# Reordering the software pipeline of an attention block across five engines: second norm partly on ScalarE, output product two steps behind

## The chip, the core and the metric

The kernel runs on one core of a Trainium2 chip. A core has TensorE (PE), VectorE (DVE), ScalarE (ACT), GpSimd (POOL) and SyncE (SP); each takes its own instructions in order and waits for the others by semaphores. The metric is the device time of one execution in microseconds.

## What is computed

One transformer block on 4 sequences of 1,024 tokens, 256 channels: a gated linear recurrence as attention, then a mixture of 8 experts (top 2, capacity bound), each behind a layer norm whose shift and scale come from a conditioning vector.

```python
h = _layernorm(x) * (1 + ca) + sa
q = h @ Wq.T;  v = h @ Wv.T                        # 256 x 256 each
state = scan(sigmoid(beta), v)                     # along the sequence
y = _layernorm(q * state) * ln_gamma + ln_beta
y = y * silu(h @ Wg.T)
x = x + ga * (y @ Wo.T)
h = _layernorm(x) * (1 + cb) + sb
x = x + gb * moe(h)                                # router logits, top 2 of 8 experts, two products each
```

## The kernel before

The attention part works on groups of 256 tokens (`TG` = 2 tiles of 128); there are 16 groups (`GROUPS`), four to a sequence. Every engine runs the same sweep of steps s (`sweep`, L332): in step s it works on several groups at different stages. Steps -2 to 3 and the last ones are written out, the middle ones are a loop of two steps a turn (even s with buffers r = 0, odd with r = 1). The order in a step is written by hand for each engine; `has(g)` drops blocks of groups that don't exist, `need` is a wait that protects a buffer.

Every matrix of float32 is split into a high and a low part, and each product (`product`, L322) is three matmuls per term: a projection of a group is 12 matmuls. The stages of group g, with their names:

- statistics of the input x on VectorE (`stats`, tiles st_x, mv_xy), two steps ahead; GpSimd makes -mean and the inverse root (`rstd`, L370: ve, nm, rs, nr). One `rstd` call of step s serves x of group s+2 and y of group s together, so it waits for both statistics
- ScalarE writes the normalised rows xn (L700); TensorE turns them into bank BX (L898); ScalarE applies the modulation (h32, L717) and makes hhi; VectorE makes hlo (L1185)
- TensorE projects value (V), query (Q) and gate (G); VectorE scans V into the state (L1141) and multiplies by Q (ysb, L1154); TensorE turns ysb into bank BY (L892), VectorE takes its statistics (st_y, mv_xy)
- ScalarE writes the normalised yn (L733), TensorE turns it into BN (L870), ScalarE applies ln_gamma and ln_beta (z, L692), VectorE multiplies by the gate (zg, L1148); ScalarE makes zghi (L707), VectorE zglo (L1169); TensorE makes the output product O (L917)
- VectorE adds x (x1, L1193) and takes statistics (st_h, mv_h); GpSimd normalises (xn2, L386), scales and shifts (L393, L399: h2, in `h2_rows`); TensorE turns h2 (BH, L924) and makes the router's logits (L885); SyncE stores x1 and h2

In steps 0 to 3 GpSimd also scales the output weights by ga for one sequence each, after its `rstd` for x and y (`scale_wo`, L526: wos, wolo), and ScalarE rounds them at the end of the same step (wohi, L743). In step 0 TensorE computes rows of the modulation (`mod_rows`, L834) and VectorE finishes them (L1063 to L1073). After the sweep come expert choice (`select` on the logits, the first part of it inside step 16), slot tables, and the expert products.

Order within a step s before, by engine, with the group in brackets:

- TensorE: V(s), BN(s-1), Q(s), router(s-3), BY(s), BX(s+1), G(s), O(s-1), BH(s-2)
- VectorE: state(s), zg(s-1), ysb(s), logits(s-3), st_x(s+2), zglo(s-1), st_y(s), hlo(s+1), x1 and st_h(s-1)
- ScalarE: z(s-1), xn(s+1), zghi(s-1), h32 and hhi(s+1), gate(s), yn(s), h2T(s-2), wohi(s)
- GpSimd: rstd h(s-2), xn2 and h2(s-2), rstd x(s+2) with y(s), scale_wo(s)

## Time and profile before

| | before |
|---|---|
| median of 3 runs | 668.2 us (668.0 to 672.2) |
| the profiled execution | 666.3 us, its span 664.6 us |
| busy: PE, DVE, ACT, POOL | 595.9, 459.2, 270.8, 395.2 us |
| PE over the whole span | 90% busy, mean granted clock 0.954 |
| chain that ended last | PE 64%, DVE 11%, POOL 9%, issue 9%, ACT 3% |

The chain of work that ended last is followed back from the end; "issue" is time in which nothing that the profile shows was waited for. In timelines each line is one instruction or a run of equal ones: start and duration in microseconds, engine, source line, operation, written tile <- read tiles, shape, count, and in brackets the idle time of the engine before it with what released it. The page's shares mix the attention sweep (up to about 210 us) with the expert products, in which TensorE is nearly always busy.

### The profile page before, as it was taken

The numbers are of one execution on the slowest core, as the hardware profiler recorded it, in microseconds if no ns is written. First come the engines' busy times: TensorE is split into PE (matmuls) and PEld (weight loads), VectorE is DVE, ScalarE is ACT, GpSimd is POOL, SyncE is SP. The second block draws the span as 40 slices with busy tenths as digits, with TensorE's granted clock in tenths as the row PEclk, the third lists the DMA queues.
The fourth block names the chain that finished last, engine by engine and source line by source line (L and its number), as shares of the span: only waits on it lengthen the run. The fifth ranks groups of instructions, "written<-read, shape, count | busy, mean of one in ns | idle before, by whom it ended". The sixth has DMA issues, their size and how long they took to land.

```text
span 664.6 us, 12419 instructions
## 1 busy us (share of the span) xinstructions
PE 595.9 (90%) x4086; PEld 552.6 (83%) x4086; DVE 459.2 (69%) x1059; ACT 270.8 (41%) x481; POOL 395.2 (59%) x462
## 2 busy tenths in 40 slices
PE   4877788888847978999999999999999999999994
PEld 2666788888845556998998998998998998999994
DVE  2775777777776814777877767987668877677653
ACT  4356565665541403543443423443415243433210
POOL 5278877877858447066565557666566754562223
PEclk9899999999976677999999999999999999999997
DMA  7469122122220127247347347557348455332213
GB/s 256 148 205 331 49 95 83 59 95 73 71 95 18 3 72 239 86 78 208 74 65 209 63 74 217 112 87 215 72 70 227 81 145 141 73 60 47 24 22 37
DMA packets 54298, 72.66 MB, mean 109 GB/s; under 512 B 9048, under 2 KB 45788, under 8 KB 53984
## 3 DMA queue, kind: packets, MB, share of 16 engines
q0 software_dynamic: 17488, 31.16, 24.4%
q1 hardware_dynamic: 35920, 39.16, 17.9%
q10 hardware_dynamic: 832, 1.58, 0.7%
q8 instruction: 35, 0.57, 0.4%
q14 instruction: 23, 0.19, 0.1%
HBM read 47.84 MB, written 24.04 MB: 108 GB/s over the span
## 4 chain that ended last, share of the span: by engine, by line
PE 64%; DVE 11%; POOL 9%; issue 9%; ACT 3%; DMA 2%; DVEq 1%; ACTq 0%; POOLq 0%; SPq 0%
PE psum L326 19%; PE psum L328 18%; PE psum L327 18%; PE psum L947 3%; PE psum L962 3%; PE psum L846 2%; POOL rs_xy L376 2%; DVE glo L1325 2%; DMA wraw<-attn_wT 1%; ACT z L692 1%; DVE W1lo L1308 1%; DVE st_y L351 1%; DVE ghi L1323 1%; DVE ysb L1154 1%; ACT yn L733 1%
## 5 line engine op out<-in xcount | busy, mean ns | idle before, releaser
L633 POOL DMA_INDIRECT out<-yb,scur x77 | 123.8, 1608 | 146.2 <-DVE yb L1297 134.5
L775 ACT ACTIVATE g<-psum,b1c 128x512 f32<-128x512 f32 (+2 forms) x168 | 101.7, 613 | 131.2 <-PE psum L328 127.3
L326 PE MATMUL psum<-W2hi,ghi 128*128 128x256 f32 (+1 forms) x536 | 151.9, 283 | 0.9 <-DVE yu L1293 0.9
L328 PE MATMUL psum<-W2hi,glo 128*128 128x256 f32 (+1 forms) x536 | 151.5, 283 | 0.0
L327 PE MATMUL psum<-W2lo,ghi 128*128 128x256 f32 (+1 forms) x536 | 151.2, 282 | 0.0
L326 PE MATMUL psum<-hThi,W1hi 128*128 128x512 f32 (+3 forms) x336 | 119.8, 356 | 2.9 <-issue 2.9
L328 PE MATMUL psum<-hThi,W1lo 128*128 128x512 f32 (+3 forms) x336 | 117.4, 349 | 0.0
L327 PE MATMUL psum<-hTlo,W1hi 128*128 128x512 f32 (+3 forms) x336 | 117.1, 348 | 0.0
L615 POOL DMA_INDIRECT xg<-token_rows,gcur x80 | 91.5, 1144 | 40.0 <-POOL gcur L608 21.8
L1325 DVE TENSOR_TENSOR glo<-g,ghi 128x512 fp32r<-128x512 f32 (+2 forms) x168 | 100.6, 599 | 5.8
L326 PEld LDWEIGHTS psum<-W2hi,ghi 128*128 128x128 f32 (+1 forms) x536 | 101.1, 189 | 1.8 <-DVE yu L1293 1.6
L327 PEld LDWEIGHTS psum<-W2lo,ghi 128*128 128x128 f32 (+1 forms) x536 | 101.3, 189 | 0.2
L328 PEld LDWEIGHTS psum<-W2hi,glo 128*128 128x128 f32 (+1 forms) x536 | 101.0, 188 | 0.0
L1323 DVE CAST ghi<-g 128x512 fp32r<-128x512 f32 (+2 forms) x168 | 66.2, 394 | 32.3 <-ACT g L775 30.5
L1293 DVE TENSOR_TENSOR yu<-psum,b2r 128x256 f32<-128x256 f32 x80 | 33.7, 422 | 69.4 <-PE psum L328 62.8
L326 PEld LDWEIGHTS psum<-hThi,W1hi 128*128 128x128 f32 x336 | 64.0, 190 | 8.3 <-issue 3.3
L328 PEld LDWEIGHTS psum<-hThi,W1lo 128*128 128x128 f32 x336 | 63.8, 190 | 5.3
L327 PEld LDWEIGHTS psum<-hTlo,W1hi 128*128 128x128 f32 x336 | 64.0, 191 | 4.7
L766 ACT ACTIVATE hThi<-psum 128x512 fp32r<-128x512 f32 (+2 forms) x48 | 22.0, 512 | 100.2 <-PE psum L962 76.8
L326 PE MATMUL psum<-hhi,whi 128*128 128x256 f32 x192 | 58.6, 305 | 2.2 <-issue 2.2
L327 PE MATMUL psum<-hlo,whi 128*128 128x256 f32 x192 | 54.7, 285 | 0.0
L328 PE MATMUL psum<-hhi,wlo 128*128 128x256 f32 x192 | 54.7, 285 | 0.0
(176 smaller groups left out, 1066.9 us busy)
## 6 DMA issues: line engine op xcount, KB each, us to landing
W1raw<-w SPq DMA_DIRECT2D x8, 1024.0 KB, 4.9
W2raw<-w SPq DMA_DIRECT2D x8, 1024.0 KB, 9.7
X<-x SPq DMA_DIRECT2D x16, 256.0 KB, 3.3
token_rows<-GB SPq DMA_DIRECT2D x16, 256.0 KB, 2.8
out<-x SPq DMA_DIRECT2D x16, 256.0 KB, 2.2
token_rows<-h SPq DMA_DIRECT2D x16, 256.0 KB, 2.6
out<-zeros SPq DMA_DIRECT2D x1, 1280.0 KB, 7.5
xg<-token_rows,gcur POOLq DMA_INDIRECT x80, 3.8
```

The lines of the kernel that those rows point to most:

```text
L326: eng.matmul(dst, lh, rh, start=(i == 0), stop=False)
L327: eng.matmul(dst, lh, rl, start=False, stop=False)
L328: mm = eng.matmul(dst, ll, rh, start=False, stop=(i == n - 1))
L615: pool.indirect_dma_start(out=xg[o][:, t, :], out_offset=None, in_=rows_dram, in_offset=bass.IndirectOffsetOnAxis(ap=gcur[o][:, t:t + 1].b ...
L633: pool.indirect_dma_start(out=out, out_offset=bass.IndirectOffsetOnAxis(ap=scur[:, t:t + 1].bitcast(U32), axis=0), in_=yb[:, t, :], in_off ...
L766: act.activation(hThi[:, k, at(o, c)], psum[:, 6 + k, 0:n], ACT.Copy).then_inc(s_thi, 1)
L775: act.activation(g32[m % NG][:, 0:n], psum[:, m % 4, 0:n], ACT.Gelu_apprx_tanh, bias=b1c[:, e, m:m + 1]).then_inc(s_gelu, 1)
L947: mm = pe.matmul(psum[:, 2, 0:2 * NC], ohlo[:, n, :, j], ohcp[:, n, :, :, j].rearrange("p a c -> p (a c)"), start=(n == 0 and j == 0), sto ...
L962: tr = pe.transpose(psum[:, 6 + k, i * P:(i + 1) * P], xg[o][:, t0 + i, k * P:(k + 1) * P], ident[:])
L1293: v.tensor_tensor(u[0:M, :], psum[0:M, 4 + (TILES_BEFORE[c] + i) % 2, 0:D], b2r[0:M, e, :], ALU.add).then_inc(s_yu, 1)
L1323: v.tensor_copy(ghi[:, m, at(o, c)], g32[m % NG][:, 0:n]).then_inc(s_ghi, 1)
L1325: v.tensor_tensor(glo[:, m, at(o, c)], g32[m % NG][:, 0:n], f32(ghi[:, m, at(o, c)]), ALU.subtract)\
```

## The change

The stages and their arithmetic stay; their order and the engine of one of them change. The drain of the sweep has one step more, and the written-out start two more (-2 to 5), so that the loop covers steps 6 to 13 and before 4 to 13. Order within a step after:

- TensorE: V(s), O(s-2), BX(s+1), Q(s), BN(s-1), G(s), BY(s), BH(s-3), router(s-4)
- VectorE: state(s), x1 and st_h(s-2), [step 0: modulation rows], ysb(s), hlo(s+1), zg(s-1), st_x(s+2), st_y(s), zglo(s-1), logits(s-4)
- ScalarE: xn(s+1), yn(s-1), h32 and hhi(s+1), z(s-1), gate(s), zghi(s-1), h2T(s-3), xn2(s-2), wohi(s)
- GpSimd: h2(s-3), rstd h(s-2), rstd x(s+2) with y(s), scale_wo(s)

xn2 moves from GpSimd to ScalarE (except for the last group, which VectorE normalises as before), and for that `rstd` makes nr for h too. The first part of `select` takes 24 tiles and before 26 (`TA`).

```diff
-            for s in range(-2, 4):
+            for s in range(-2, 6):
                 step(s, s % 2)
-            with eng.Fori(2, GROUPS // 2 - 1) as i:
+            with eng.Fori(3, GROUPS // 2 - 1) as i:
                 step(2 * i, 0)
                 step(2 * i + 1, 1)
-            for s in range(GROUPS - 2, GROUPS + 3):
+            for s in range(GROUPS - 2, GROUPS + 4):
                 step(s, s % 2)
...
             eng.tensor_tensor(rs, ve, neghalf[:, kinds], ALU.pow).then_inc(s_rs[n], 1)
-            if n == "xy":
-                eng.wait_ge(s_rs[n], done + 3)
-                eng.tensor_tensor(nrs[n][r][:, kinds], nm, rs, ALU.mult).then_inc(s_rs[n], 1)
-
-        def h2_rows(eng, g, q):
-
-            eng.wait_ge(s_rs["h"], 3 * g + 3)
+            eng.wait_ge(s_rs[n], done + 3)
+            eng.tensor_tensor(nrs[n][r][:, kinds], nm, rs, ALU.mult).then_inc(s_rs[n], 1)
+
+        def h2_normed(eng, g, q):
+
+            eng.wait_ge(s_rs["h"], 4 * g + 3)
             hold(eng)
             for t in range(TG):
                 eng.tensor_scalar(xn2[q][:, t, :], x1[q][:, t, :], of(nms, "h", q)[:, t:t + 1],
                                    of(rss, "h", q)[:, t:t + 1], ALU.add, ALU.mult).then_inc(s_xn2, 1)
+
+        def h2_rows(eng, g, q):
+
             if isinstance(g, int) and g == 0:
                 eng.wait_ge(s_mb, 16 * 2)
...
-                g, q = s - 2, r
-                if has(g):
-                    need(pool, s_h2, TG * (g - 1))
+                q = 1 - r
+                g = s - 3
+                if has(g) and not (isinstance(g, int) and g == GROUPS - 1):
+                    h2_rows(pool, g, q)
+                g = s - 2
+                if has(g):
+                    need(pool, s_xn2, TG * (g - 1))
                     pool.wait_ge(s_mv["h"], TG * g + TG)
                     hold(pool)
-                    rstd(pool, "h", q, slice(0, 1), 3 * g)
-                    if not (isinstance(g, int) and g == GROUPS - 1):
-                        h2_rows(pool, g, q)
-
+                    rstd(pool, "h", r, slice(0, 1), 4 * g)
```

ScalarE (the blocks stand in the order given above):

```diff
                                        scale=of(rss, "x", q)[:, t:t + 1]).then_inc(s_xn, 1)
                 g = s - 1
                 if has(g):
...
+                    act.wait_ge(s_rs["xy"], scaled_y(g))
+                    need(act, s_ynT, g - 1)
+                    for t in range(TG):
+                        act.activation(yn[q][:, t, :], bank(BY)[:, t, :], ACT.Identity,
+                                       bias=of(nrs, "y", q)[:, t:t + 1],
+                                       scale=of(rss, "y", q)[:, t:t + 1]).then_inc(s_yn, 1)
                 g = s + 1
                 if has(g):
                     b = g // GPB
                     act.wait_ge(s_h32, KD * (g + 1))
                     need(act, s_g, g - 1)
                     act.activation(hhi[q][:], h32[q][:], ACT.Copy).then_inc(s_hhi, 1)
+                g = s - 1
+                if has(g):
+                    act.wait_ge(s_ynT, g + 1)
+                    need(act, s_zg, g - 1)
+                    if isinstance(g, int) and g == 0:
+                        act.wait_ge(s_small, 16 * 5)
+                    for k in range(KD):
+                        act.activation(z[q][:, k, :], bank(BN)[:, k, :], ACT.Identity, bias=bcol[:, k:k + 1],
+                                       scale=gcol[:, k:k + 1]).then_inc(s_z, 1)
                 g = s
                 if has(g):
                     act.wait_ge(s_g, g + 1)
                     need(act, s_zg, g - 1)
                     act.activation(gate[r][:], bank(BG), ACT.Silu).then_inc(s_gate, 1)
...
+                g = s - 1
+                if has(g):
+                    act.wait_ge(s_zg, g + 1)
+                    need(act, s_o, g - 1)
+                    act.activation(zghi[q][:], zg[q][:], ACT.Copy).then_inc(s_zghi, 1)
+                g = s - 3
                 if has(g):
                     act.wait_ge(s_h2T, g + 1)
                     need(act, s_lg, g - 1)
...
+                    act.activation(h2T[q][:], bank(BH), ACT.Copy).then_inc(s_h2Ts, 1)
+                g = s - 2
+                if has(g) and not (isinstance(g, int) and g == GROUPS - 1):
+                    act.wait_ge(s_rs["h"], 4 * g + 4)
+                    need(act, s_h2, TG * (g - 1))
+                    hold(act)
+                    for t in range(TG):
+                        act.activation(xn2[r][:, t, :], x1[r][:, t, :], ACT.Identity,
+                                       bias=of(nrs, "h", r)[:, t:t + 1],
+                                       scale=of(rss, "h", r)[:, t:t + 1]).then_inc(s_xn2, 1)
```

TensorE:

```diff
                     pe.wait_ge(s_hlo, g + 1)
                     need(pe, s_state, KD * g)
                     project(1, g, r, s_v, bank(BV))
...
+                g = s - 2
                 if has(g):
                     b = g // GPB
                     pe.wait_ge(s_zghi, g + 1)
                         pe.wait_ge(s_wo, 3 * B)
                     for t in range(TG):
                         ts = slice(t * P, (t + 1) * P)
...
+                        product(pe, bank(BO)[:, t, :], [(zghi[r][:, k, ts], zglo[r][:, k, ts], wohi[:, b, k, :],
                                                          wolo[:, b, k, :]) for k in range(KD)],
                                 s_o if t == TG - 1 else None)
...
+                g = s + 1
+                if has(g):
+                    pe.wait_ge(s_xn, TG * (g + 1))
+                    need(pe, s_h32, KD * g)
+                    need(pe, s_lgs, g - 5)
+                    turn(bank(BX), xn[q], q).then_inc(s_xT, 1)
+                g = s
+                if has(g):
+                    need(pe, s_y, g)
+                    project(0, g, r, s_q, bank(BQ))
+                    if isinstance(g, int) and g == 0:
+                        mod_rows(BH, 2)
+                g = s - 1
+                if has(g):
+                    pe.wait_ge(s_yn, TG * (g + 1))
+                    need(pe, s_z, KD * g)
+                    turn(bank(BN), yn[q], q).then_inc(s_ynT, 1)
+                g = s
+                if has(g):
+                    need(pe, s_gate, g)
+                    project(2, g, r, s_g, bank(BG))
+                g = s
+                if has(g):
+                    pe.wait_ge(s_y, g + 1)
+                    need(pe, s_yn, TG * g)
+                    turn(bank(BY), ysb[r], r).then_inc(s_yT, 1)
+                g = s - 3
                 if has(g):
                     pe.wait_ge(s_h2, TG * (g + 1))
                     need(pe, s_h2Ts, g)
...
+                    turn(bank(BH), h2[q], q).then_inc(s_h2T, 1)
+                g = s - 4
+                if has(g):
+                    pe.wait_ge(s_h2Ts, g + 1)
+                    need(pe, s_lgs, g)
+
+                    pe.wait_ge(s_h32, KD * (min(g + 6, GROUPS) if isinstance(g, int) else g + 6))
+                    for t in range(TG):
+                        for k in range(KD):
+                            mm = pe.matmul(psum[:, BX, t * E:(t + 1) * E], h2T[r][:, k, t * P:(t + 1) * P], rw[:, k, :],
+                                           start=(k == 0), stop=(k == KD - 1))
+                    mm.then_inc(s_lg, 1)
```

VectorE:

```diff
+            def x_stats(g, r):
+
+                v.wait_ge(s_x[r], 16 * (g // 2 + 1))
+                stats(v, "x", g, r, [X[:, TG * g + t, :] for t in range(TG)])
+
             def step(s, r):
                 q = 1 - r

                 if isinstance(s, int) and s == GROUPS:
                     select(slice(0, TA), 0)
...
+                if isinstance(s, int) and s == GROUPS + 2:
+                    h2_normed(v, GROUPS - 1, q)
+                    h2_rows(v, GROUPS - 1, q)
                 g = s
                 if has(g):

                             init = state[:, k, bass.ds(at, 1)]
                         v.tensor_tensor_scan(state[:, k, r * GT:(r + 1) * GT], lamt[:, k, :], bank(BV)[:, k, :],
                                              init, ALU.mult, ALU.add).then_inc(s_state, 1)
...
+                g = s - 2
+                if has(g):
+                    v.wait_ge(s_o, g + 1)
+                    need(v, s_x1c[r], 16 * (g // 2))
+                    need(v, s_xn2, TG * (g - 1))
+                    v.tensor_tensor(x1[r][:], X[:, bass.ds(TG * g, TG), :], bank(BO), ALU.add).then_inc(s_x1, 1)
+                    v.wait_ge(s_x1, g + 1)
+                    stats(v, "h", g, r, [x1[r][:, t, :] for t in range(TG)])
+                if isinstance(s, int) and s == -1:
+                    x_stats(s + 2, r)
+                    mod_columns()
+                    attn_w_lo()
+                if isinstance(s, int) and s == 0:
+                    mod_rows(BH, 1)
                 g = s
                 if has(g):
                     v.wait_ge(s_q, g + 1)
                     v.wait_ge(s_state, KD * (g + 1))
                     need(v, s_yT, g - 1)
                     v.tensor_tensor(ysb[r][:], bank(BQ), state[:, :, r * GT:(r + 1) * GT], ALU.mult).then_inc(s_y, 1)
...
                 g = s + 1
                 if has(g):
                     v.wait_ge(s_hhi, g + 1)
                     mod_rows(BO, 0)
                 g = s - 1
                 if has(g):
...
+                    v.wait_ge(s_z, KD * (g + 1))
+                    v.wait_ge(s_gate, g + 1)
+                    need(v, s_zghi, g - 1)
+                    v.tensor_tensor(zg[q][:], z[q][:], gate[q][:], ALU.mult).then_inc(s_zg, 1)
+                g = s + 2
+                if has(g) and not (isinstance(s, int) and s == -1):
+                    x_stats(g, r)
+                g = s
+                if has(g):
+                    v.wait_ge(s_yT, g + 1)
+                    stats(v, "y", g, r, [bank(BY)[:, t, :] for t in range(TG)])
+                g = s - 1
+                if has(g):
+                    v.wait_ge(s_zghi, g + 1)
+                    need(v, s_o, g - 1)
+                    v.tensor_tensor(zglo[q][:], zg[q][:], f32(zghi[q][:]), ALU.subtract).then_inc(s_zglo, 1)
+                g = s - 4
+                if has(g):
+                    v.wait_ge(s_lg, g + 1)
+                    v.tensor_tensor(LG[:, bass.ds(TG * g, TG), :],
+                                    psum[:, BX, 0:TG * E].rearrange("p (t e) -> p t e", t=TG),
+                                    rb[:].unsqueeze(1).broadcast_to([P, TG, E]), ALU.add).then_inc(s_lgs, 1)
+                if isinstance(s, int) and s == GROUPS:
+                    select(slice(0, TA), 1)

             sweep(v, step)
+            v.wait_ge(s_rs["h"], 4 * GROUPS)

```

## Rows read from the trace of the kernel before

**Rows 1.** Timeline of step 7 into 8, all engines, in order of start
```profile
98.90 0.68 DVE L1154 TENSOR_TENSOR ysb<-psum,state 128x512 f32<-128x512 f32 x1
...
99.89 0.76 DVE L351 BATCH_NORM_STATS2 st_x<-X 128x6 f32 x2 [0.23 <-issue]
...
101.05 0.66 DVE L1169 TENSOR_TENSOR zglo<-zg,zghi 128x512 fp32r<-128x512 f32 x1
...
101.63 0.76 DVE L351 BATCH_NORM_STATS2 st_y<-psum 128x6 f32<-128x256 f32 x2
...
102.56 0.25 DVE L360 BATCH_NORM_AGGREGATE mv_xy<-st_y 128x2 f32<-128x6 f32 x2 [0.18 <-DVE st_y L351]
...
103.09 0.55 POOL L373 TENSOR_SCALAR ve_xy<-mv_xy 128x4 f32<-128x4 f32 x1
...
105.15 0.20 POOL L379 TENSOR_TENSOR nr_xy<-nm_xy,rs_xy 128x4 f32<-128x4 f32 x1
...
105.39 1.02 ACT L733 ACTIVATE yn<-psum,nr_xy,rs_xy 128x256 f32<-128x256 f32 x2 [2.18 <-POOL nr_xy L379]
...
106.54 0.65 PE L846 MATMUL psum<-ident,yn 128*128 128x128 f32 x4 [1.01 <-ACT yn L733]
...
106.95 0.36 PE L326 MATMUL psum<-hhi,whi 128*128 128x256 f32 x1
...
107.31 1.02 ACT L692 ACTIVATE z<-psum,bcol,gcol 128x256 f32<-128x256 f32 x2 [0.41 <-PE psum L846]
...
108.22 1.09 ACT L700 ACTIVATE xn<-X,nr_xy,rs_xy 128x256 f32 x2
...
108.46 0.69 DVE L1148 TENSOR_TENSOR zg<-z,gate 128x512 f32<-128x512 f32 x1 [0.27 <-ACT z L692]
...
108.46 0.96 PE L885 MATMUL psum<-rw,h2T 128*128 128x8 f32 x8
...
109.07 0.68 DVE L1154 TENSOR_TENSOR ysb<-psum,state 128x512 f32<-128x512 f32 x1
```
**Rows 2.** Line L1154 (ysb) in three windows: count, ns, first and last start
```profile
L1154 DVE TENSOR_TENSOR ysb<-psum,state x5: 678/684/692, 20.3 to 67.0; 128x512 f32<-128x512 f32 x5
...
L1154 DVE TENSOR_TENSOR ysb<-psum,state x9: 678/679/685, 88.9 to 169.3; 128x512 f32<-128x512 f32 x9
...
L1154 DVE TENSOR_TENSOR ysb<-psum,state x16: 678/681/692, 20.3 to 178.9; 128x512 f32<-128x512 f32 x16
```
**Rows 3.** Waits, 88.93 to 169.3 us: total us, times, longest
```profile
DVE zg L1148 <- ACT z L692: 4.1, 8, 0.7
...
DVE x L1193 <- PE psum L328: 3.7, 8, 0.5
```
**Rows 4.** Timeline, 73.5 to 78 us: a projection and the scan after it
```profile
73.77 0.36 PE L326 MATMUL psum<-hhi,whi 128*128 128x256 f32 x1
...
75.49 1.39 DVE L1141 TENSOR_TENSOR_SCAN state<-lamt,state,psum 128x256 f32<-128x256 f32 x2 [1.29 <-PE psum L328]
```
**Rows 5.** Timeline of step 0: modulation rows and scaled output weights
```profile
19.65 1.88 PE L834 MATMUL psum<-wm,sct 128*4 128x512 f32 x4
...
23.39 0.38 DVE L1063 COPY modraw<-psum 4x256 f32<-4x256 f32 x1
...
25.45 0.67 DVE L1185 TENSOR_TENSOR hlo<-h,hhi 128x512 fp32r<-128x512 f32 x1
...
26.15 1.41 POOL L533 TENSOR_TENSOR wos<-wraw,MB 128x256 f32<-128x256 f32 x2
...
27.59 0.63 ACT L743 ACTIVATE wohi<-wos 128x512 fp32r<-128x512 f32 x1 [0.35 <-POOL wos L533]
```
**Rows 6.** Windows: length, then PE, PEld, DVE, ACT, POOL busy, clock, DMA
```profile
24.00:26.00 2.00, 0.00 (x0) 0.00 (x0) 1.93 (x6) 0.85 (x2) 1.76 (x4) 1.00 0.16 55
...
26.00:28.00 2.00, 1.78 (x8) 1.81 (x9) 0.12 (x1) 1.43 (x3) 1.56 (x3) 0.54 0.03 6
...
46.00:48.00 2.00, 0.29 (x3) 0.09 (x1) 1.62 (x4) 0.00 (x0) 1.92 (x3) 1.00 0.93 311
```

More of the change, by code:

```diff
@@ L178, in adaln_block @@
         rss = {n: two(f"rs_{n}", [P, len(n), TG]) for n in ("xy", "h")}
-        nrs = {"xy": two("nr_xy", [P, 2, TG])}
+        nrs = {n: two(f"nr_{n}", [P, len(n), TG]) for n in ("xy", "h")}
         def of(tiles, n, r):
@@ L354, in stats @@
             if n == "h":
-                need(eng, s_rs["h"], 3 * (g - 1))
+                need(eng, s_rs["h"], 4 * (g - 1))
             else:
@@ L684, in step @@
                         act.activation(whi[:, w], wraw[:, w], ACT.Copy).then_inc(s_whi, 1)
-                g = s - 1
-                if has(g):
-                    act.wait_ge(s_ynT, g + 1)
-                    need(act, s_zg, g - 1)
-                    if isinstance(g, int) and g == 0:
-                        act.wait_ge(s_small, 16 * 5)
-                    for k in range(KD):
-                        act.activation(z[q][:, k, :], bank(BN)[:, k, :], ACT.Identity, bias=bcol[:, k:k + 1],
-                                       scale=gcol[:, k:k + 1]).then_inc(s_z, 1)
                 g = s + 1
@@ L704, in step @@
                 if has(g):
-                    act.wait_ge(s_zg, g + 1)
-                    need(act, s_o, g - 1)
-                    act.activation(zghi[q][:], zg[q][:], ACT.Copy).then_inc(s_zghi, 1)
+                    act.wait_ge(s_rs["xy"], scaled_y(g))
[4 more added lines that the diff above has]
+                                       scale=of(rss, "y", q)[:, t:t + 1]).then_inc(s_yn, 1)
                 g = s + 1
@@ L916, in step @@
                         ts = slice(t * P, (t + 1) * P)
-                        product(pe, bank(BO)[:, t, :], [(zghi[q][:, k, ts], zglo[q][:, k, ts], wohi[:, b, k, :],
+                        product(pe, bank(BO)[:, t, :], [(zghi[r][:, k, ts], zglo[r][:, k, ts], wohi[:, b, k, :],
                                                          wolo[:, b, k, :]) for k in range(KD)],
                                 s_o if t == TG - 1 else None)
-                g = s - 2
+                g = s + 1
[25 more added lines that the diff above has]
+                g = s - 3
                 if has(g):
@@ L923, in step @@
                     need(pe, s_h2Ts, g)
-                    turn(bank(BH), h2[r], r).then_inc(s_h2T, 1)
+                    turn(bank(BH), h2[q], q).then_inc(s_h2T, 1)
[9 more added lines that the diff above has]
+                    mm.then_inc(s_lg, 1)
             sweep(pe, step)
@@ L1154, in step @@
                     v.tensor_tensor(ysb[r][:], bank(BQ), state[:, :, r * GT:(r + 1) * GT], ALU.mult).then_inc(s_y, 1)
-                g = s - 3
-                if has(g):
-                    v.wait_ge(s_lg, g + 1)
-                    v.tensor_tensor(LG[:, bass.ds(TG * g, TG), :],
-                                    psum[:, BX, 0:TG * E].rearrange("p (t e) -> p t e", t=TG),
-                                    rb[:].unsqueeze(1).broadcast_to([P, TG, E]), ALU.add).then_inc(s_lgs, 1)
-                g = s + 2
-                if has(g):
-                    v.wait_ge(s_x[r], 16 * (g // 2 + 1))
-                    stats(v, "x", g, r, [X[:, TG * g + t, :] for t in range(TG)])
-                g = s - 1
-                if has(g):
-                    v.wait_ge(s_zghi, g + 1)
-                    need(v, s_o, g - 1)
-                    v.tensor_tensor(zglo[q][:], zg[q][:], f32(zghi[q][:]), ALU.subtract).then_inc(s_zglo, 1)
-                if isinstance(s, int) and s == GROUPS:
-                    select(slice(0, TA), 1)
-                g = s
-                if has(g):
-                    v.wait_ge(s_yT, g + 1)
-                    stats(v, "y", g, r, [bank(BY)[:, t, :] for t in range(TG)])
-                if isinstance(s, int) and s == 0:
-                    mod_rows(BH, 1)
-                if isinstance(s, int) and s == -1:
-                    mod_columns()
-                    attn_w_lo()
                 g = s + 1
@@ L1189, in step @@
                 if has(g):
-                    v.wait_ge(s_o, g + 1)
-                    need(v, s_x1c[q], 16 * (g // 2))
-                    need(v, s_xn2, TG * (g - 1))
-                    v.tensor_tensor(x1[q][:], X[:, bass.ds(TG * g, TG), :], bank(BO), ALU.add).then_inc(s_x1, 1)
-                    v.wait_ge(s_x1, g + 1)
-                    stats(v, "h", g, q, [x1[q][:, t, :] for t in range(TG)])
+                    v.wait_ge(s_z, KD * (g + 1))
[22 more added lines that the diff above has]
+                    select(slice(0, TA), 1)
             sweep(v, step)
+            v.wait_ge(s_rs["h"], 4 * GROUPS)
             for k in range(TOPK):
```

55 lines of the change are left out of this document (1 added, 54 removed).

## The prediction

> **What bounds the kernel now.** I read the page first: the chain that ended last is TensorE's for 64%, but in the expert products, which the change leaves alone. So only the sweep matters, and in it I asked which loop of dependencies sets the length of a step. The mark is the start of ysb: in the loop it comes 8 times in 88.9 to 169.3 us, 10.05 us a step [rows 2]. The timeline of one step shows the loop that closes on itself [rows 1]: ysb at 98.90, statistics of x, zglo, statistics of y, which end at 102.81 (102.56 + 0.25), GpSimd's rstd (ve at 103.09 to nr at 105.15), yn at 105.39, its turn at 106.54, z at 107.31, zg at 108.46, the next ysb at 109.07. Each is started by the one before. VectorE is the engine nearest to full: it loses 4.1 + 3.7 = 7.8 us in 8 steps to others (zg for z, x1 for TensorE) [rows 3]; without these it would take (80.4 - 7.8)/8 = 9.1 us a step, issue gaps and waits on itself included.
>
> **The new loop.** The change takes yn, BN and z off the way to ysb. But it puts another in their place. BX(s+1) now stands ahead of Q(s) on TensorE, xn(s+1) is what it turns, and xn(s+1) waits for the rstd of step s-1, which also waits for the statistics of y(s-1), thus for ysb(s-1). So: rstd, xn, BX, Q, and then two ways on. One is ysb, hlo, zg on VectorE; the other BN (behind Q), z, zg. Both meet in zg, which now stands ahead of both statistics. Counted from nr, by rows of the loop [rows 1, 4]:
>
> - nr to the first ScalarE instruction 0.24 (105.15 to 105.39); xn 1.09; to its turn 0.13 (106.41 to 106.54); the turn to the next product 0.41 (106.54 to 106.95). Q starts at 1.87.
> - Q takes 1.51 (106.95 to 108.46, 12 matmuls): BN at 3.38. Turn to z 0.77, z 1.02, to zg 0.13: zg at 5.30.
> - By the other way: a product's start to its reader on VectorE is 1.72 (73.77 to 75.49), so ysb at 3.59, hlo at 4.20, zg free to go at 4.81 (0.61 each, as zg to ysb). BN and z are later by 0.5.
> - zg 0.61, st_x 1.16 (99.89 to 101.05), st_y to its end 1.18 (101.63 to 102.81), to ve 0.28, ve to nr 2.06 (103.09 to 105.15): 10.59.
>
> The same addition for the loop of before (0.24 + 1.02 + 0.13 + 0.77 + 1.02 + 0.13 + 0.61, ysb to st_x 0.99, 1.16, zglo 0.58, 1.18, 0.28, 2.06) gives 10.17 where 10.05 is measured; I take the 0.12 off: 10.47, or 0.42 more a step. Eight steps: **+3.4 us**. If z is early enough to cost zg nothing, 0.49 less: 9.98, -0.6 us in eight. If an issue gap as ahead of st_x (0.23) comes on top, +1.8.
>
> What else moves lies beside this. xn2 costs ScalarE about 1.1 us a step (as xn, two instructions) at the end of its step, where it would otherwise wait for nr (2.18 before yn); GpSimd gains the like, but its rstd waits for y, not for GpSimd, so the gain is hidden. If that cover were gone (ScalarE late for xn), each step would grow by up to 1.1. O, two steps behind, has its operands (zglo) just after the statistics of y and runs while rstd is made; x1 and st_h fall into the same gap on VectorE. SyncE's stores keep their order: h2 of a group is queued ahead of x1 of the next, both come one step later, and x1 has its buffer for two steps. The one nr more for h costs GpSimd 0.20, beside.
>
> **The start.** Step 0: VectorE must finish the modulation rows before ysb(0). TensorE's part ran 19.65 to 21.53 with ysb beside it at 20.3; behind a turn more (0.4) it ends at 21.9. VectorE then takes 25.45 - 23.39 = 2.06: ysb(0) at 24.0, **+3.7** [rows 2, 5]. On from there: hlo, two statistics and rstd, 0.61 + 0.61 + 1.16 + 1.18 + 0.28 + 2.06, less 0.35 as the step is written out (the last written-out step took 9.6, 178.9 - 169.3, against 10.05 in the loop [rows 2]; a part of that is a smaller rstd) gives nr(0) at 29.5. Now wohi(s), the last instruction of ScalarE's step, stands ahead of xn(s+2), and it waits for wos, which GpSimd makes after nr: 0.20 + 1.44 + 0.63 instead of 0.24, 2.0 us on the loop in each of steps 0 to 3 [rows 5]. Before, yn went first and only z came behind it. xn at 31.8, turn, Q, ysb(1) at 31.8 + 1.09 + 0.13 + 0.41 + 1.72 = 35.2.
>
> TensorE has then been idle for over 5 us. Before, idle from about 24 to 26 was followed by a granted clock of 0.54 (between 1.2 and 2.4 GHz), 8 matmuls in 1.78 us, 0.22 each where the row of Q has 0.126: 12 of them cost 1.2 more [rows 1, 6]. So ysb(1) at 36.4. The stretch 46 to 48, nearly as idle, kept the full clock [rows 6], so the same idleness decides nothing by itself. The Trainium skill's page "TensorE: Matmul & The Clock Gate", section "HAM oscillation — how this bites in real kernels", has it that waits between batches can throttle the engine anew before every batch. By that rule steps 2 to 4 would each pay too, and the sum would be 3.6 higher; I keep to the rows, with one such payment.
>
> Steps 2 to 4 take 10.47 - 0.35 + 2.0 = 12.1 each: ysb(4) at 72.7, before 67.0. There the old kernel had long steps too ((67.0 - 20.3)/4 = 11.7 on average), from GpSimd's queue with xn2 and wolo in it; that part of the change is real, and the new loop eats it. Steps 5 and 6 are written out, 10.1 each: ysb(6) at 92.9 against 88.9, **+4.0**. Then the loop, +3.4.
>
> **The end.** Step 15 has no xn, so Q(15) doesn't wait for rstd: TensorE's own work from Q(14) is three more products, turns and the router before O(13) and Q(15), and VectorE's x1 and st_h come last, about 8.6 us after ysb(14) where it was 9.6: **-1.0**. From ysb(15) on the chain (statistics, yn, z, zg, zghi, zglo, O, x1, h2, turn, router, `select`) is the same; the extra step puts router(14) behind BH(15), under a microsecond, and 8 tiles are left to select and not 6. I take 0 (-0.5 to +1.5).
>
> Sum: 4.0 + 3.4 - 1.0 + 0 = +6.4 on the profiled execution's 666.3 us, 672.7; the median of the runs is 1.9 above that execution, so 674.6. The 0.35 is the coarsest term, with about 0.1 a step in it for six written-out steps; I say **674 us**.
>
> **The rivals.**
> - *z keeps up.* zg goes straight after hlo. 13 steps by 0.5 less: 668, no change. For it: zg's lead over need is only 0.5, and the order of turns and waits on ScalarE (hhi, then z) could shift. Against: Q and BN are back to back on TensorE, and nothing lets BN begin sooner. Chance 0.25.
> - *Clock falls in steps 2 to 4.* There TensorE has two gaps a step in the new loop: about 1.8 us before zglo lets O go, and 3.3 before BX. Three times 1.2 to 1.5: 678 to 679, slower. Chance 0.18.
> - *Faster.* xn doesn't end last in ten of the steps, and the sweep settles at VectorE's own 9.1 us: 10 x 1.3 less, 661; with the early steps as well, 652. It decides if nr comes before TensorE has done O(s-1), which needs the time from ysb to nr to be 1.3 us shorter than the rows add up to. What speaks for it: GpSimd and VectorE are relieved of some of their waits, x1 (3.7) and zg (4.1) [rows 3]. Against: the loop above is made of instructions whose lengths don't change. Chance 0.12.
> - *The forecast,* 670 to 678: 0.45.
>
> **How the numbers follow.** About 1% (6.7 us) is what a measurement of this kernel can tell from no change. The forecast's own spread lies around +0.9%, so it gives 0.24 to within 1% and 0.21 to slower. The first rival gives 0.23 and 0.02, the clock 0.18 to slower, the faster one 0.11 and 0.01. Together faster 0.11, within 1% 0.48, slower 0.41. The range leaves out the faster rival's far part and the worst sums of clock and issue gaps: 663 to 681.
>
> **What would show it.** In the profile after: TensorE idle ahead of BX's turn in every loop step, released by ScalarE's xn, and ScalarE's xn by GpSimd's nr; zg waiting for z by 0.3 to 0.5; no wait of TensorE for yn. ysb at 24 in step 0, some 36 in step 1, 12 us apart up to step 4, 10.4 to 10.6 in the loop. wohi waiting for wos with xn behind it. A low granted clock near 33. The forecast is wrong if ysb is less than 10 us apart in the loop, if xn is found ready when TensorE comes to it, or if the first ysb is not late.

## The result, and the profile after

| | before | changed |
|---|---|---|
| median of the runs side by side (4 each) | 668.1 us | 679.7 us (678.4 to 682.0) |
| ratio, 95% interval | | 1.0173 [1.0144, 1.0201] |
| the profiled execution, its span | 666.3, 664.6 us | 681.95, 680.2 us |
| busy: PE, DVE, ACT, POOL | 595.9, 459.2, 270.8, 395.2 us | 600.7, 454.2, 285.7, 367.4 us |
| mean granted clock over the span | 0.954 | 0.941 |
| chain that ended last | PE 64%, DVE 11%, POOL 9%, issue 9%, ACT 3% | PE 64%, DVE 11%, issue 8%, POOL 7%, ACT 5%, DMA 4% |

The change costs 11.6 us. The mark of the prediction, the start of ysb, splits it. These are the 16 ysb of the changed kernel (line L1180 now), first for the whole sweep, then for 98 to 183 us: count, ns, first and last start. They answer to [rows 2].

```profile
L1180 DVE TENSOR_TENSOR ysb<-psum,state x16: 669/692/694, 24.7 to 190.5; 128x512 f32<-128x512 f32 x16
...
L1180 DVE TENSOR_TENSOR ysb<-psum,state x9: 692/692/694, 99.3 to 182.2; 128x512 f32<-128x512 f32 x9
```

With the other starts read from the timeline, and tabc, the first table that the routing hands to the expert part, as the mark of the sweep's end:

| start, us | ysb(0) | (1) | (2) | (3) | (4) | (6) | (14) | (15) | tabc |
|---|---|---|---|---|---|---|---|---|---|
| before | 20.3 | 31.5 | 41.6 | 54.2 | 67.0 | 88.9 | 169.3 | 178.9 | 237.8 |
| changed | 24.7 | 37.1 | 51.3 | 64.6 | 77.9 | 99.3 | 182.2 | 190.5 | 249.5 |
| later by | 4.4 | 5.6 | 9.7 | 10.4 | 10.9 | 10.4 | 12.9 | 11.6 | 11.7 |

So the loss is 10.4 in the written-out steps and 2.5 in the loop, 1.3 comes back in step 15, and the drain takes what it took (59.0 for 58.9). 11.7 at tabc is the 11.6 of the medians. The spans of the two profiled executions differ by 3.9 more, behind tabc; the last section has that.

**The loop.** Timeline of the changed kernel, step 7 into 8, the instructions of the new ring:

```profile
105.77 0.20 POOL L378 TENSOR_TENSOR nr_xy<-nm_xy,rs_xy 128x4 f32<-128x4 f32 x1
...
106.21 1.09 ACT L694 ACTIVATE xn<-X,nr_xy,rs_xy 128x256 f32 x2 [2.59 <-POOL nr_xy L378]
...
107.36 0.66 PE L858 MATMUL psum<-ident,xn 128*128 128x128 f32 x4 [1.28 <-ACT xn L694]
...
107.77 0.36 PE L326 MATMUL psum<-hhi,whi 128*128 128x256 f32 x1
...
109.27 0.60 PE L858 MATMUL psum<-ident,yn 128*128 128x128 f32 x4
...
109.47 0.69 DVE L1180 TENSOR_TENSOR ysb<-psum,state 128x512 f32<-128x512 f32 x1 [0.95 <-PE psum L328]
...
109.91 1.02 ACT L727 ACTIVATE z<-psum,bcol,gcol 128x256 f32<-128x256 f32 x2
...
110.08 0.68 DVE L1185 TENSOR_TENSOR hlo<-h,hhi 128x512 fp32r<-128x512 f32 x1
...
110.96 0.69 DVE L1193 TENSOR_TENSOR zg<-z,gate 128x512 f32<-128x512 f32 x1 [0.20 <-ACT z L727]
...
111.57 0.75 DVE L351 BATCH_NORM_STATS2 st_x<-X 128x6 f32 x2
...
112.74 0.76 DVE L351 BATCH_NORM_STATS2 st_y<-psum 128x6 f32<-128x256 f32 x2
...
114.11 0.48 POOL L373 TENSOR_SCALAR ve_xy<-mv_xy 128x4 f32<-128x4 f32 x1 [3.30 <-DVE mv_xy L360]
...
116.10 0.20 POOL L378 TENSOR_TENSOR nr_xy<-nm_xy,rs_xy 128x4 f32<-128x4 f32 x1
```

From nr to nr it is 10.33, and the brackets name what the engines on the way waited for: nr for xn, xn for its turn, Q's last product for ysb, z for zg, the statistics of y for GpSimd. The waits of the same kernel over eight loop steps (total us, times, longest) show it as a sum. GpSimd, which has given xn2 away, stands idle 3.2 us a step until the statistics of y are there.

```profile
POOL ve_xy L373 <- DVE mv_xy L360: 25.8, 8, 3.3
ACT xn L694 <- POOL nr_xy L378: 21.1, 8, 2.7
PE psum L858 <- ACT xn L694: 10.2, 8, 1.4
DVE ysb L1180 <- PE psum L328: 7.7, 8, 1.0
DVE x L1166 <- PE psum L328: 6.2, 8, 0.9
...
DVE zg L1193 <- ACT z L727: 0.8, 4, 0.2
```

**The first steps.** Timeline of the changed kernel, steps 0 to 2:

```profile
24.66 0.67 DVE L1180 TENSOR_TENSOR ysb<-psum,state 128x512 f32<-128x512 f32 x1
...
30.17 0.20 POOL L378 TENSOR_TENSOR nr_xy<-nm_xy,rs_xy 128x4 f32<-128x4 f32 x1
...
31.76 0.63 ACT L755 ACTIVATE wohi<-wos 128x512 fp32r<-128x512 f32 x1 [7.05 <-POOL wos L535]
...
32.30 1.08 ACT L694 ACTIVATE xn<-X,nr_xy,rs_xy 128x256 f32<-128x256 f32 x2
...
33.43 1.11 PE L858 MATMUL psum<-ident,xn 128*128 128x128 f32 x4 [5.76 <-ACT xn L694]
...
42.83 0.36 PE L326 MATMUL psum<-wohi,zghi 128*128 128x256 f32 x1 [1.88 <-issue]
...
44.17 0.39 PE L328 MATMUL psum<-wohi,zglo 128*128 128x256 f32 x1
...
46.46 1.08 ACT L694 ACTIVATE xn<-X,nr_xy,rs_xy 128x256 f32<-128x256 f32 x2
...
47.59 1.12 PE L858 MATMUL psum<-ident,xn 128*128 128x128 f32 x4 [3.04 <-ACT xn L694]
...
48.36 0.56 PE L326 MATMUL psum<-hhi,whi 128*128 128x256 f32 x1
...
51.25 0.69 DVE L1180 TENSOR_TENSOR ysb<-psum,state 128x512 f32<-128x512 f32 x1 [4.67 <-PE psum L328]
```

And four windows of the changed kernel, one in step 1, two in step 2, one in step 3 (columns as in [rows 6]):

```profile
32.00:34.00 2.00, 0.57 (x3) 0.57 (x4) 0.00 (x0) 2.00 (x5) 1.27 (x1) 0.50 1.03 286
...
44.00:46.00 2.00, 0.56 (x4) 0.26 (x3) 1.29 (x4) 0.07 (x1) 1.82 (x4) 0.55 0.84 248
46.00:48.00 2.00, 0.41 (x2) 0.41 (x3) 0.43 (x3) 2.00 (x5) 1.28 (x2) 0.50 1.08 383
...
62.00:64.00 2.00, 2.00 (x12) 2.00 (x11) 0.00 (x0) 1.65 (x3) 1.92 (x4) 0.50 0.04 8
```

wohi waits for wos and xn(2) stands behind it, as forecast: 2.13 us from nr to xn, where the loop has 0.44. But the granted clock is at 0.50, its lower level (1.2 GHz), after each of the gaps ahead of BX, not after the first alone. It doesn't fall at the same place each time: in step 1 inside the gap (near 30.5), in step 2 already in O (near 44.2, behind 1.88 us idle and ahead of the 3.04), in steps 3 and 4 just after the turn has begun (near 61.2 and 74.9). In step 2 the turn to the first product takes 0.77 and that to ysb 2.89 (48.36 to 51.25), where step 7 has 0.41 and 1.70: 1.55 us more on the ring.

### The profile page after: what moved, and what is told of

Read it like the earlier page. It is cut to its first block, busy times and chain, and to the rows that moved or that the text cites. A ratio compares the mean times of both kernels' runs of the same rounds, so it can differ in the third digit from the quotient of the medians.

```text
span 680.2 us, 12382 instructions
## 1 busy us (share of the span) xinstructions
PE 600.7 (88%) x4086; PEld 557.1 (82%) x4086; DVE 454.2 (67%) x1059; ACT 285.7 (42%) x511; POOL 367.4 (54%) x448
## 4 chain that ended last, share of the span: by engine, by line
PE 64%; DVE 11%; issue 8%; POOL 7%; ACT 5%; DMA 4%; DVEq 1%; ACTq 0%; POOLq 0%; SPq 0%
PE psum L326 18%; PE psum L328 18%; PE psum L327 18%; PE psum L858 3%; PE psum L959 3%; PE psum L974 2%; POOL rs_xy L376 2%; DMA W2raw<-w 2%; ACT xn L694 2%; DVE glo L1344 2%; ACT z L727 2%; DVE st_x L351 2%; DVE st_y L351 1%; DMA wraw<-attn_wT 1%; DVE mv_xy L360 1%
## 5 line engine op out<-in xcount | busy, mean ns | idle before, releaser
L326 PEld LDWEIGHTS psum<-hThi,W1hi 128*128 128x128 f32 x336 | 64.4, 192 | 10.9 <-issue 3.3
L327 PEld LDWEIGHTS psum<-hTlo,W1hi 128*128 128x128 f32 x336 | 64.6, 192 | 4.7
```

Of the source, the lines that this page charges most:

```text
L326: eng.matmul(dst, lh, rh, start=(i == 0), stop=False)
L327: eng.matmul(dst, lh, rl, start=False, stop=False)
```

## The experiments

The times are medians with the ratio to the kernel before on the same chip, the marks (ysb, tabc) those of one profiled execution each; "step" is from ysb to ysb. Edits are to the changed kernel unless another is named.

| edit | ysb(0) | (1) | (4) | (6) | (14) | tabc | median us | ratio, 95% |
|---|---|---|---|---|---|---|---|---|
| none | 24.7 | 37.1 | 77.9 | 99.3 | 182.2 | 249.5 | 679.7 | 1.0173 [1.0144, 1.0201] |
| Q ahead of BX | 24.0 | 28.9 | 67.6 | 90.9 | 173.1 | 241.0 | 673.5 | 1.0104 [1.0064, 1.0145] |
| modulation rows later | 20.6 | 34.8 | 75.3 | 96.5 | 179.3 | 246.5 | 677.1 | 1.0139 [1.0104, 1.0175] |
| wohi later | 24.1 | 34.8 | 67.6 | 90.7 | 173.5 | 241.0 | 671.9 | 1.0083 [1.0054, 1.0113] |
| fill in steps 1 to 4 | 25.0 | 36.0 | 72.5 | 93.6 | 176.4 | 243.7 | 672.2 | 1.0071 [1.0050, 1.0092] |
| roots of x and y apart | 24.0 | 36.7 | 77.2 | 96.1 | 169.4 | 236.7 | 670.7 | 1.0039 [1.0017, 1.0061] |
| zg behind both statistics | 25.4 | 37.9 | 74.0 | 94.3 | 173.7 | 243.3 | 675.9 | 1.0127 [1.0073, 1.0181] |
| rows, wohi, zg later | 19.9 | 32.1 | 64.7 | 86.5 | 165.8 | 236.1 | 669.4 | 1.0014 [0.9995, 1.0034] |
| xn2 back on GpSimd | 24.6 | 37.1 | 77.9 | 99.3 | 182.8 | 252.4 | 681.1 | 1.0187 [1.0148, 1.0226] |
| roots apart, rows and wohi later | 21.6 | 30.2 | 66.8 | 88.5 | 161.6 | 228.9 | 659.2 | 0.9852 [0.9822, 0.9882] |
| the same with fill | 21.6 | 33.5 | 69.5 | 88.3 | 161.5 | 228.1 | 659.0 | 0.9871 [0.9849, 0.9893] |
| the same, weight loads later, no fill | 20.4 | 28.9 | 62.8 | 86.2 | 159.5 | 226.8 | 659.8 | 0.9866 [0.9832, 0.9900] |
| kernel before, roots apart | 20.3 | 31.5 | 68.6 | 94.8 | 187.9 | 256.7 | 683.3 | 1.0223 [1.0184, 1.0261] |

### Is the clock the missing part? Fill in steps 1 to 4

```diff
+ if isinstance(s, int) and 1 <= s <= 4: fill(8, s)     # behind V(s) on TensorE
  ... O(s - 2) ...
+ if isinstance(s, int) and 1 <= s <= 4: fill(13, s)    # ahead of BX(s + 1)
```

fill(n) is n matmuls of 512 columns into bank BX, which the turn that follows overwrites.

> The changed kernel with idle time of TensorE filled in steps 1 to 4 only: 8 matmuls of 512 columns behind V(s) and 13 ahead of BX(s+1), into the bank that BX overwrites; nothing else changes. Theory A (what steps 2 to 4 take over the forecast 12.1 us is TensorE at 1.2 GHz behind its waits): granted clock 1.00 from 28 to 70 us, steps 2 to 4 at 12.0 to 12.4, ysb(1) about 1.3 earlier, total 674 to 675. Rival (a wait for data, such as the transfers that are busy from 30 to 62 us, makes these steps long): clock up but the steps still 13.3 to 14, total 679 to 681.

Steps 1 to 4 took 10.9, 12.4, 12.0 and 12.2, where they had taken 12.5, 14.1, 13.4 and 13.3. One window of this run, to be held against the same window above:

```profile
46.00:48.00 2.00, 1.81 (x16) 1.74 (x16) 0.00 (x0) 2.00 (x5) 1.75 (x4) 1.00 1.09 370
```

TensorE did work for nothing and the kernel became 7.5 us faster (5.8 by tabc), more than theory A had. At the full clock, steps 2 to 4 take 12.2 on average: the 12.1 of the prediction's sum. The ring was added up rightly; the clock was not.

### Are wohi and the modulation rows on the ring?

```diff
  # ScalarE, step s
- wohi(s), last instruction of the step
+ wohi(s - 1), behind yn(s - 1)
```

> The changed kernel with wohi of step s moved on ScalarE from the end of step s to behind yn in step s+1, so that xn doesn't wait for the scaled output weights. Theory A (wohi costs 2.0 us in each of steps 1 to 4, and with TensorE's wait ahead of BX shortened from 3 us to 1 the clock stays up in steps 2 to 4, another 1.2 to 1.6 each): ysb(1) at 35, steps 2 to 4 at 10.2 to 10.6 us each where they took 14.1, 13.4 and 13.3, total 667 to 669. Rival (the clock falls all the same, or GpSimd's wolo and second norm then end last): steps of 11.5 to 12, total 672 to 674. If wohi is nothing on this path: 679.

Steps 2 to 4: 11.0, 10.4 and 11.4. That is 2.7 a step less, more than the 1.7 that wohi itself put between nr and xn; the window 46 to 48 of this run has TensorE busy throughout at a clock of 1.00, so the shorter gap also kept the clock there. Behind the fall of step 1 it fell again around 62 and 75 us, in steps 4 and 5 (11.4 and 12.2), which gave some back. So 671.9 us lies between theory A and its rival.

```diff
  # VectorE, step 0
- mod_rows(BH, 1) ahead of ysb(0)
+ mod_rows(BH, 1) behind the statistics of y(0)
```

> The changed kernel with the modulation rows of step 0 put back behind the statistics of y on VectorE. Theory A (the late rows shift everything after them): ysb(0) at 20.5 to 21 and not 24.7, all later marks about 3.7 earlier, total 676. Rival (step 1 waits for something else, such as the scaled output weights, which wait for the broadcast of ga until about 25): ysb(1) less than 1 us earlier, total 679.

ysb(0) came 4.1 us sooner, ysb(1) only 2.4. On TensorE the modulation rows and G(0) still stand ahead of BY's turn, and st_y now waits for that turn, which it didn't in the changed kernel. Timeline of this run:

```profile
24.55 0.76 DVE L351 BATCH_NORM_STATS2 st_y<-psum 128x6 f32<-128x256 f32 x2 [1.59 <-PE psum L858]
```

Of a late start of 4.4 us, 3.0 were real at tabc.

### Which order on TensorE and VectorE

```diff
  # TensorE, step s
- BX(s + 1), Q(s)
+ Q(s), BX(s + 1)
```

> The changed kernel with one swap on TensorE: Q(s) stands ahead of BX(s+1), so ysb no longer waits for the normalised rows xn. Changed kernel: ysb at 24.7 (step 0), 37.1 (1), 77.9 (4), 99.3 (6), 182.2 (14), 10.38 us a step in the loop, 679.7 us. Theory A (the step is a ring rstd, xn, BX, then Q and BN, z, zg, statistics of y; Q is only a part of its upper branch): with Q out of the way BN follows BX at once, but z on ScalarE still stands behind h32 and hhi, which wait for the same BX: xn end, turn 0.13, to h32 0.9, h32 1.02, hhi 0.63, z: z starts about when it did. Loop 10.2 to 10.5, ysb itself 1.5 to 2 earlier against zg, zg waiting for z by some 2 us; total 677 to 681. Theory B (Q behind BX is by itself what costs): loop near VectorE's 9.1 to 9.5, total about 668 to 672.

The loop kept its 10.1 and 10.7 by turns: with Q first, xn's turn is still behind nr, and the ring now closes through h32, hhi and hlo, for which VectorE waits. Timeline of this run:

```profile
133.87 0.69 DVE L1185 TENSOR_TENSOR hlo<-h,hhi 128x512 fp32r<-128x512 f32 x1 [0.72 <-ACT hhi L719]
```

So theory A was right of the loop and wrong of the total: the first steps gained. Steps 1 and 2 took 4.8 and 14.9, steps 3 to 5 11.8 to 12.0, and 8.5 us were won by tabc.

```diff
  # VectorE, step s
- hlo(s + 1), zg(s - 1), st_x(s + 2), st_y(s)
+ hlo(s + 1), st_x(s + 2), st_y(s), zg(s - 1)
```

> The changed kernel with zg moved on VectorE from ahead of the statistics of x and y to behind them, nothing else. Theory A (the ring closes through z and zg because zg stands ahead of both statistics): the wait for z (0.2 a step) and zg's own 0.6 leave the ring, st_y then waits for BY's turn: ysb to the end of y's statistics from 4.3 to about 3.7; loop 9.5 to 9.9, the written-out steps shorter by the same, total 671 to 674. Rival (O then comes too late, since zglo follows zg by 1.4 us, and BX waits for TensorE): loop 10.2 to 10.6, total 678 to 682.

The loop went from 10.4 to 9.9: taking zg's 0.61 out ahead of nr gave 0.4 a step, 6.2 at tabc with the early steps. The total, 675.9, is above theory A's. Together with the two edits above:

> The changed kernel with three edits at once: modulation rows behind the statistics in step 0, wohi behind yn in the next step, zg behind the statistics. If they add up: ysb(0) at 20.5, steps 1 to 4 at about 10.5, loop 9.5 to 9.9: total 658 to 662, below the kernel before (667.1). If they don't (the clock falls in steps 1 to 3, as it did when only the rows were moved): 664 to 668.

669.4 us, no difference from before, and more than either sum had. Of 3.0 + 8.5 + 6.2 = 17.7 us that the three had won at tabc alone, 13.4 were won together.

### Is it the joint roots that close the ring?

```diff
  # GpSimd, step s
- wait mv_x(s + 2); wait mv_y(s); rstd("xy")         # one call, one semaphore
+ wait mv_x(s + 2); rstd("x")                        # own semaphore; xn waits for this one only
+ wait mv_y(s);     rstd("y")
```

> The changed kernel with the rstd call of x(s+2) and y(s) on GpSimd split in two with a semaphore each, x first, so that xn no longer waits for the statistics of y; GpSimd has three small instructions more a step. Changed kernel: 10.15 and 10.67 us in turn in the loop, 679.7 us. Theory A (the ring runs through rstd of y into xn): xn starts about 1.4 us earlier (nr of x some 1.1 after the end of y's statistics and not 2.5), Q, BN and z move up until yn ends last, 1.8 to 2 us behind the start of x's chain; loop 9.7 to 9.9 on the mean, total 674 to 676. Rival (ScalarE's or TensorE's own order is full by then): loop within 0.1 of 10.4, total 679 to 681.

The loop went to 9.1 and 9.4 by turns, 9.16 on average over the eight steps, lower than either theory put it. The waits of this run over 110 to 160 us (six steps; xn stood 2.6 us a step before):

```profile
DVE x L1168 <- PE psum L328: 5.2, 6, 0.9
ACT xn L696 <- POOL nr_xy L379: 4.6, 6, 0.8
ACT yn L704 <- POOL nr_xy L379: 2.5, 6, 0.5
```

This shows the prediction's ring by cutting it: xn no longer depends on ysb of the step before, and 1.2 us a step are gone. The step now lies where the prediction put VectorE's own length, 9.1, but not for that reason: that 9.1 had the waits for z and for O taken off, and here VectorE still waits 0.9 a step for O (the row of x1, "x"). What closes the step now is VectorE's queue with O in it; no run took that apart.

The same edit on the kernel before:

> The kernel before, with only the reciprocal roots of x and y computed apart, x first, each with its own semaphore. Its order does not have xn behind the roots of y of the same step on the ring: xn(s+1) stands behind z(s-1) on ScalarE. Theory A, the ring of the changed order is what the split opens: here the loop steps stay at 9.9 to 10.1 us and the time within 1% of before, 664 to 671 us. Theory B, the joint roots cost either order the same: loop steps of 9.1 to 9.4 us and a total near 658 us.

Both theories missed. It took 683.3 us, slower by 2.2%, with loop steps of 11.6 on average. Timeline of this kernel, GpSimd and ScalarE:

```profile
98.48 0.25 DVE L360 BATCH_NORM_AGGREGATE mv_xy<-st_y 128x2 f32<-128x6 f32 x2 [0.24 <-DVE st_y L351]
...
98.95 0.55 POOL L374 TENSOR_SCALAR ve_xy<-mv_xy 128x2 f32<-128x2 f32 x1
...
100.96 0.22 POOL L374 TENSOR_SCALAR ve_xy<-mv_xy 128x2 f32<-128x2 f32 x1
...
102.36 0.20 POOL L380 TENSOR_TENSOR nr_xy<-nm_xy,rs_xy 128x2 f32<-128x2 f32 x1
102.59 1.02 ACT L735 ACTIVATE yn<-psum,nr_xy,rs_xy 128x256 f32<-128x256 f32 x2 [3.44 <-POOL nr_xy L380]
```

In the old order the ring goes through y [rows 1]. GpSimd has just ended h2 when both statistics are there, makes x's roots first (98.95) and y's from 100.96. From the end of the statistics of y (98.73) to nr's end (102.56) it is 3.83 us, where the joint call took 2.54 (102.81 to 105.35). 1.29 a step more is the greater part of the 1.6; the rest goes with the clock, which this loop has at 0.85 over 110 to 160 us and the kernel before at 1.00:

```profile
110.00:160.00 50.00, 42.84 (x305) 42.26 (x304) 33.06 (x86) 27.17 (x52) 37.52 (x74) 0.85 0.21 73
```

That the clock costs the rest is read and not shown: no run filled this loop. The trace is also that of one of the three executions with a mean clock near 0.92; the other three had 0.941 to 0.945 and took 679.3 to 680.9 us.

So x's roots ahead of y's are worth 1.2 us a step in the new order, and cost 1.6 in the old one. GpSimd, relieved of xn2, has the idle time for two calls; whether the split would pay without that relief was not run.

### Was the move of xn2 worth anything?

```diff
  # ScalarE
- xn2(s - 2), at the end of the step
  # GpSimd
+ xn2 in front of h2_rows (two tensor_scalar, as before the change)
```

> The changed kernel with one part undone: the normalised rows of the second norm (xn2) made on GpSimd again, just ahead of h2, and not on ScalarE; all else as changed. Theory A (the move is hidden: GpSimd waits for the statistics of y by 3 us in every step of the changed kernel, ScalarE for nr by 2.6): loop 10.3 to 10.5 as before the undoing, first steps within 0.5 each, total 678 to 682. Rival (GpSimd was what bounded, and moving the norm off it is what the change gains): steps 2 to 4 longer by 1.5 to 2 us each and the loop over 10.8, total 686 to 690.

681.1 us; the first steps are the same to 0.1, the loop 0.1 a step longer, and tabc 2.9 later, most of it behind ysb(15). In the steps of this order the move is hidden, as the prediction had it. The totals, 1.0187 and 1.0173, are not told apart by their intervals.

### A version that beats both

The three cuts on different parts of the ring together: roots apart, modulation rows later, wohi later.

> Three edits of the changed kernel together: the reciprocal roots of x and y computed apart with x first, the modulation rows of step 0 behind the statistics of y on VectorE, wohi behind yn on ScalarE. Alone they brought the first table copy of the routing (tabc) from 249.5 us to 236.7, 246.5 and 241.0, that is 12.8, 3.0 and 8.5 earlier. Theory A, that these are three separate costs of the new order: most of it adds up (of three such edits before, 13.4 of 17.7 did), tabc at 227 to 231, loop steps of 9.1 to 9.4 us, total 657 to 663 us, faster than before. Theory B, that VectorE's own work bounds the loop near 9.3 and that what is won in the first steps is lost to a lower clock there: tabc at 233 to 237 and the total at 665 to 670, no better than before. Theory C, that the expert part starts earlier but then waits for its own weights: tabc as in A, but the time from tabc to the end 434 us or more in place of 430.

659.2 us, 1.5% faster than before and 20.5 us faster than the changed kernel; tabc at 228.9 and the loop at 9.1, as theory A said. The new order pays once its own ring is cut. One step stood out: ysb(4) came 16.35 us after ysb(3). Timeline of this kernel:

```profile
64.85 0.69 DVE L1168 TENSOR_TENSOR x<-X,psum 128x512 f32<-128x512 f32 x1 [4.63 <-issue]
```

Two runs went after what was left. The one with fill on top:

> The same three edits and 21 matmuls of 512 columns in each of steps 1 to 4, written into a bank whose content is overwritten by the turn that follows. Theory A, that the half clock in steps 1 to 4 costs on the ring: the windows from 28 to 72 show a granted clock of 1.00 and the ysb starts 1 to 4 come 2 to 6 us sooner in all, total 2 to 5 us under the one without fill. Theory B, that with wohi out of the ring the matmuls at half clock have slack: the starts stay within 1 us, or come later by the fill's own 4.7 us a step (21 x 0.22) where it lies on the path.

The clock was 1.00 over 28 to 72 us (0.90 without fill), yet neither theory's numbers came: ysb(1) to ysb(3) were 3.3, 4.8 and 6.9 later, and steps 4 and 5 gave it back, ysb(6) being equal. In this order, whose gaps are short, the fill cost as much as it gave back. And the one with the loads moved:

> The kernel with the three edits together (split roots, modulation rows later, wohi later), and on top of them the loads of W2raw and b2r, 1 MB each, moved on SyncE's queue from ahead of the stores of group 0 to behind those of group 3. In the three-edit kernel ysb(4) comes 16.35 us after ysb(3): x1 of group 3 on VectorE stands idle 4.63 us until 64.85, and its buffer is free only when the store of group 1's x1 has landed, which was issued at 56.98 while the DMA engines moved 361 to 387 GB/s of weights. Theory A, the store is what x1 waits for: the wait goes, ysb(4) comes 11 to 12.5 us after ysb(3) or sooner, ysb(6) 3 to 5 us earlier than at 88.46, total 654 to 657 us. Theory B, x1 waits for TensorE or the clock there and not for the store: ysb(4) within 1 us of 66.77 and the total unchanged at 659. Theory C, the loads only meet later stores: the same 4 us are lost between ysb(5) and ysb(9), total 658 to 660.

x1's idle time of 4.6 us is gone, and ysb(4) came 13.3 after ysb(3), so x1 had been waiting for its store. But ysb(5) then took 13.5 where it had taken 11.7. Waits of this run, 44 to 90 us:

```profile
PEld psum L862 <- POOL h L402: 5.5, 2, 3.3
PE psum L862 <- POOL h L402: 5.0, 2, 3.1
DVE state L1163 <- PE psum L328: 4.8, 2, 2.6
```

GpSimd's h2 was next late: TensorE's turn BH stands behind it, V(s) behind the turn, and the clock fell again (0.50 in 56 to 60 and 68 to 72 us). ysb(6) was 2.2 us earlier, where theory A had 3 to 5; 2.1 were won at tabc and none that the total shows: 659.8.

## Why the prediction was right or wrong

The range and the sign of the sum held, 674 forecast for 679.7; by its steps:

| step of the prediction | forecast | measured |
|---|---|---|
| ysb(0) late by the modulation rows | +3.7 | +4.4 |
| step 1, with one fall of the clock | 12.4 | 12.5 |
| steps 2 to 4 | 12.1 each | 14.1, 13.4, 13.3 |
| steps 5, 6 | 10.1 each | 10.4, 11.0 |
| loop step | 10.47 | 10.36 |
| loop, 8 steps | +3.4 | +2.5 |
| step 15 | -1.0 | -1.3 |
| drain | 0 | +0.1 |

- **The step that failed** is "I keep to the rows, with one such payment". TensorE was at the lower clock for the turn of xn and Q in each of steps 1 to 4, not in step 1 alone. The three steps 2 to 4 cost 4.5 us more than the sum had, 1.5 each, and the run with fill took them back to 12.2. The argument from "the stretch 46 to 48, nearly as idle, kept the full clock" compared one stretch of the old order [rows 6] with two gaps that come back in every step: in step 2, 1.88 us ahead of O and 3.04 ahead of BX, and the clock fell between the two. The rival with this mechanism was written down, at 678 to 679 with a chance of 0.18. It is the case that came, and the stated range held because its upper end, 681, had been drawn past this rival's price. Luck has a part in how well the clock alone seems to fill the miss of 5 us: the other terms missed by +0.7, +1.2, -0.9 and -0.3, which nearly cancel (to 0.7).
- The Trainium skill's page "TensorE: Matmul & The Clock Gate", section "HAM oscillation — how this bites in real kernels", which the prediction set aside, has waits between batches throttling the engine before each batch. The windows at 32, 46 and 62 us agree, with 0.50 each, and the 3.6 for three steps that the prediction worked out by that rule stands beside 4.5 measured.
- **The ring** was right in its order and, but for two parts, in its sizes. Its sum of 10.47 measured 10.36: zg waited for z in only 4 of 8 steps, by 0.2, where 0.49 a step was charged; nr to xn took 0.44 and not 0.24. The split roots showed it from the other side.
- **The late start** was undersized by 0.7: TensorE's modulation rows began at 20.64, 0.99 later than in [rows 5], where a turn of 0.4 was charged. The turn took its 0.4; the other 0.59 is V(0), which began at 17.18 and not 16.59 because the first modulation matmuls ahead of it ended later, which no edit of the order explains. VectorE's own part was right (2.10 from 22.56 to ysb for 2.06).
- **wohi** cost 1.7 (2.13 from nr to xn less 0.44) where 2.0 was said, plus, by what it does to the gap, a part of the clock.
- **Steps 5 and 6** took 10.4 and 11.0: the 0.35 taken off for a step that is written out was wrong by 0.6 a step. It came from step 15 of the old kernel, which has no xn; the prediction called it its coarsest term.
- xn2, the stores and the drain were costed at nothing and cost nothing that shows before ysb(15); in the three-edit kernel one store did, with the 4.6 us of x1.
- "Faster" as a rival put its price rightly, if for another reason: with nr for x early, the step is 9.16, but VectorE still waits for O. But its condition, an nr that comes earlier of itself, does not hold in this order; it takes the edit to the roots.

## To carry to other kernels

When an order of work is turned round, write down for every loop that closes on itself which semaphore closes it, and look first for one that serves two tiles of different steps: here the new order was 1.7% slower than the old with a joint call for x and y, 0.4% slower without it, and 1.5% faster once two waits in the first steps were gone too. The same split in the old order costs 2.2%, since there it puts x ahead of y on the ring: an edit is good or bad only with its order. Price a gap of TensorE ahead of work on the ring at both clocks, and in each step where it recurs; where a single fill test is cheap, it says at once whether a slow step is late work or a slow clock.
